# Cross attention of a perceiver: 32 batches written out instead of a loop over pairs

## What was changed

Each engine's 32 batches are written out one after the other with Python integers, so that all waits compare with constants and all addresses are constants. The loop and its register arithmetic go on SyncE, GpSimd, TensorE, ScalarE and VectorE, and so do the calls of `own_wait` in this stage. The instructions that compute, their order on each engine and the waits' meaning stay.

```diff
-def per_batch(eng, body):
-
-    body(0, 0, 0)
-    body(1, 0, 1)
-    with eng.Fori(1, B // 2 - 1) as pair:
-        for par in range(2):
-            body(pair * 2 + par, pair, par)
-    body(B - 2, B // 2 - 1, 0)
-    body(B - 1, B // 2 - 1, 1)
...
-                                 ins["ctxT"][:, bass.ds(b, 1), :].rearrange("(c p) b n -> p (c b) n", p=P)
+                                 ins["ctxT"][:, b:b + 1, :].rearrange("(c p) b n -> p (c b) n", p=P)
...
-                with sp.Fori(0, B // 2 - 1) as pair:
-                    for par in range(2):
-                        sp.wait_ge(values_done, pair * 2 + par + 1)
-                        sp.wait_ge(hide_ready, pair * 2 + par + 1)
-                        load(pair * 2 + par + 2, par)
+                for b in range(B - 2):
+                    sp.wait_ge(values_done, b + 1)
+                    sp.wait_ge(hide_ready, b + 1)
+                    load(b + 2, b % 2)
...
                     pe.wait_ge(ptlast_ready, b + 1)
-                    own_wait(pe, k)
                     pe.wait_ge(lastvg_ready, b + 1)
-                    own_wait(pe, k)
                     if seen(b, 1):
                         pe.wait_ge(heads_ready, b)
-                        own_wait(pe, k)
...
-                per_batch(pe, body)
+                for b in range(B):
+                    body(b, b // 2, b % 2)
...
-                        QT[:, :, bass.ds(b * S, S)].unsqueeze(2).broadcast_to([P, C, HG, S]),
+                        QT[:, :, b * S:b * S + S].unsqueeze(2).broadcast_to([P, C, HG, S]),
...
                         dve.wait_ge(scores_done, NG * b + g + 1)
-                        own_wait(dve, k)
```

More of the change, by code:

```diff
@@ L456, in load @@
                         sp.dma_start(mask[h * S:(h + 1) * S, par, :],
-                                     ins["mask"][bass.ds(b, 1), 0].rearrange("b q n -> (b q) n")
+                                     ins["mask"][b:b + 1, 0].rearrange("b q n -> (b q) n")
                                      ).then_inc(mask_loaded[par], 16)
@@ L485, in body @@
                         pool.wait_ge(masked_ready, NG * (b - 1))
-                    own_wait(pool, k)
                     nc.gpsimd.tensor_scalar(hide[:, par, :], mask[:, par, :], 0.0, MASKED,
@@ L492, in body @@
                         pool.wait_ge(av_done, b - 1)
-                    own_wait(pool, k)
-                    nc.gpsimd.tensor_copy(lastVg[:, par, :], lastV_by_group[:, bass.ds(b, 1), :].rearrange("g b d -> g (b d)")
+                    nc.gpsimd.tensor_copy(lastVg[:, par, :], lastV_by_group[:, b:b + 1, :].rearrange("g b d -> g (b d)")
                                           ).then_inc(lastvg_ready, 1)
-                per_batch(pool, body)
+                for b in range(B):
+                    body(b, b // 2, b % 2)
                 residual.gpsimd(pool)
@@ L659, in body @@
                         values_out(b + 2, par)
-                per_batch(act, body)
+                for b in range(B):
+                    body(b, b // 2, b % 2)
                 residual.scalar(act)
@@ L697, in attention_out @@
                     dve.wait_ge(heads_ready, b + 1)
-                    nc.vector.tensor_reduce(attnT[:, :, bass.ds(b * S, S)],
+                    nc.vector.tensor_reduce(attnT[:, :, b * S:b * S + S],
                                             heads[:, :, :, :].rearrange("p c h q -> p c q h"), AX.X, ALU.add
@@ L732, in body @@
                         shares(b + 1, 1 - par)
-                per_batch(dve, body)
+                for b in range(B):
+                    body(b, b // 2, b % 2)
                 dve.wait_ge(attn_ready, B)
```

## What the kernel has to compute

```python
def _L0_xattn_ref(q, k, v, mask, Wq, bq, Wk, bk, Wv, bv, Wo, bo):
    b = q.shape[0]                      # 32; q is 32 x 32 x 256, k and v are 32 x 257 x 256
    qh = (q @ Wq + bq).reshape(b, -1, H, HD).transpose(0, 2, 1, 3)
    kh = (k @ Wk + bk).reshape(b, -1, H, HD).transpose(0, 2, 1, 3)
    vh = (v @ Wv + bv).reshape(b, -1, H, HD).transpose(0, 2, 1, 3)
    scores = jnp.einsum('bhqd,bhkd->bhqk', qh, kh) / jnp.sqrt(jnp.float32(HD))
    scores = jnp.where(mask == 0, jnp.float32(-1000000000.0), scores)
    p_attn = jax.nn.softmax(scores, axis=-1)
    x = jnp.einsum('bhqk,bhkd->bhqd', p_attn, vh)
    x = x.transpose(0, 2, 1, 3).reshape(b, -1, H * HD)
    return x @ Wo + bo

x = x + _L0_xattn_ref(_layernorm(x), ctx_1024, ctx_1024, mask, ...)
# then local attention, experts, slot attention, causal attention, experts
```

## The kernel as it stood

| | before |
|---|---|
| time, median of 3 | 1463.31 us |
| profiled execution: time, span | 1463.72 us, 1461.9 us |
| instructions in the trace | 26283 |
| TensorE matmul busy | 1235.3 us (84%) |
| VectorE busy | 671.3 us (46%) |
| ScalarE busy | 546.1 us (37%) |
| GpSimd busy | 386.5 us (26%) |
| code brought in by DMA (queues q8 and q14) | 25 packets, 0.41 MB; 24 packets, 0.20 MB |
| 75 to 105 us, in the loop: TensorE busy, granted clock | 29.30 of 30 us, 1.00 |
| the same stretch: VectorE, ScalarE, GpSimd busy | 17.14, 16.77, 5.25 us |

### Its profile

The page is one execution under the profiler, slowest core; times in us unless marked ns, Lnnn a source line. Parts: engine busy times, 40 slices in busy tenths (PEclk is TensorE's granted clock), DMA queues, the critical chain, the costliest instruction groups (busy, mean ns, idle before and its releaser), DMA issues. The chain is left out here.

```text
span 1461.9 us, 26283 instructions
## 1 busy us (share of the span) xinstructions
PE 1235.3 (84%) x7816; PEld 962.8 (66%) x7817; DVE 671.3 (46%) x1852; ACT 546.1 (37%) x1581; POOL 386.5 (26%) x507
## 2 busy tenths in 40 slices
PE   5999999877678799991599999996998499999993
PEld 3777777646676699990244444443587488889893
DVE  3555555546874300006245454556375333334343
ACT  2555555512231344440334353532242044444441
POOL 3121211134521222224211111120373123333331
PEclk9999999978788899995599999998899589999997
DMA  6211111033001566652823030300000457888774
GB/s 209 59 43 52 45 50 48 22 120 111 0 0 37 178 199 200 199 165 61 268 79 116 0 115 1 114 1 1 0 1 1 132 167 241 234 230 229 255 241 128
DMA packets 105073, 159.06 MB, mean 109 GB/s; under 512 B 20376, under 2 KB 81722, under 8 KB 105024
## 3 DMA queue, kind: packets, MB, share of 16 engines
q1 hardware_dynamic: 100608, 146.39, 33.0%
q0 software_dynamic: 4416, 12.06, 2.4%
HBM read 149.20 MB, written 9.18 MB: 108 GB/s over the span
## 5 line engine op out<-in xcount | busy, mean ns | idle before, releaser
L1879 PE MATMUL ps<-e_xT,e_win 128*128 128x128 f32 x2208 | 260.3, 279 | 12.4 <-DMA e_bin<-in_L_ffn_bg_dram 7.2
L1879 PEld LDWEIGHTS ps<-e_xT,e_win 128*128 128x128 f32 x2208 | 256.9, 195 | 20.7 <-issue 19.2
L1890 PE MATMUL ps<-w_second,e_hT 128*128 x736 | 166.5, 379 | 0.0
L1890 PEld LDWEIGHTS ps<-w_second,e_hT 128*128 128x128 f32 x736 | 136.3, 190 | 16.6
L2064 DVE SCALAR_TENSOR_TENSOR e_hT<-e_tanh,e_gelu 128x128 f32<-128x128 f32 x184 | 58.5, 318 | 164.5 <-ACT e_tanh L1923 162.9
L1920 ACT ACTIVATE e_gelu<-ps,e_bin 128x128 f32<-128x128 f32 x184 | 67.6, 367 | 140.1 <-PE ps L1879 131.4
L1926 ACT ACTIVATE e_hT<-ps,e_bin 128x128 f32<-128x128 f32 x184 | 67.5, 367 | 90.9 <-PE ps L1879 78.4
L639 ACT ACTIVATE ca_probs<-ca_masked,ca_nbias 128x257 f32<-128x257 f32 x128 | 63.5, 498 | 70.7 <-DVE ca_nbias L714 70.7
L1764 POOL DMA_INDIRECT y_rows<-e_y,e_scatter_at x46 | 48.7, 1060 | 129.2 <-DVE e_y L2088 121.0
L2088 DVE TENSOR_TENSOR e_y<-ps,e_bout 128x256 f32<-128x256 f32 x23 | 9.8, 425 | 150.1 <-PE ps L1890 150.1
L710 DVE CUSTOM_DVE_ANT_0 ca_masked<-ps,ca_hide 128x257 f32<-128x257 f32 x128 | 49.4, 424 | 41.7 <-PE ps L545 41.7
(11 more groups left out here) (293 smaller groups left out, 2390.8 us busy)
## 6 DMA issues: line engine op xcount, KB each, us to landing
e_win<-in_L_ffn_W_dram SPq DMA_DIRECT2D x23, 1024.0 KB
e_win<-in_L_ffn_Wi_dram SPq DMA_DIRECT2D x23, 1024.0 KB, 8.5
e_win<-in_L_ffn_Wg_dram SPq DMA_DIRECT2D x23, 1024.0 KB, 9.5
ca_ctxT<-in_ctxT_dram SPq DMA_DIRECT2D x32, 257.0 KB, 2.8
sa_ctxT<-in_ctxT_dram SPq DMA_DIRECT2D x16, 514.0 KB, 4.1
w_second<-in_L_ffn_W_dram SPq DMA_DIRECT2D x8, 1024.0 KB, 12.4
sa_rows<-in_ctx_dram SPq DMA_DIRECT2D x32, 256.0 KB
w_second<-in_L_ffn_Wo_dram SPq DMA_DIRECT2D x8, 1024.0 KB, 12.6
```

Of the source, the lines that this page charges most:

```text
L1879: last = nc.tensor.matmul(ps[:, HB + n % 4, i * SLOT:(i + 1) * SLOT], w[:, par, c, n * P:(n + 1) * P], xT[:, c, :], start=c == 0, stop=c = ...
L1890: last = nc.tensor.matmul(ps[:, YB, 0:D], hT[:, par, n, :], k.w_second[:, one, n, :].rearrange("p e d -> p (e d)"), start=n == 0, stop=n = ...
```

## Timing with the edit

The kernel now needs 0.56% less time.

The kernel after takes 1452.94 us (median of seven runs, 1451.45 to 1455.59) against 1460.73 us for the kernel before on the same chip (1458.22 to 1464.41). The ratio is 0.9944 with a 95% interval of 0.9929 to 0.9960: 5.8 to 10.4 us are gained, 7.8 by the medians. The forecast was 1456.2 us, 7.1 us less than the 1463.3 then known.

What follows compares the result with a forecast made beforehand. TensorE was taken to bound the kernel where the change acts. Per pair, 0.17 us for the trip's end plus 2 x 0.17 for increments give 0.51 us; 14 trips gain 7.1 us: 1463.3 - 7.1 = 1456.2 us, between 1447 and 1464 us.

Steps and rivals of the forecast that it cites:

- TensorE's queue is what bounds: Middle of the cross attention: TensorE's idle time is short and due to issue; faster issue on ScalarE, GpSimd or SyncE buys nothing.
- The trip's end costs 0.17 us: TensorE, values' start to transposes' start: 1.94 us across a trip's end against 1.77 us within, 0.17 us more per pair.
- The increments ahead of the last-key products cost 0.17 us a batch: TensorE idles 0.17 us on issue where its semaphore increments stand; removing them gains 2 x 0.17 us a pair.
- Once TensorE gains 0.34 us, the softmax chain becomes the limit: VectorE's scaling of the probabilities ends 0.34 us before the transposes needing it; beyond that gain the softmax chain limits.
- VectorE's increments may bring the scores a little forward: VectorE's increments ahead of each mask step go, which may bring the scores' second half forward a little; no size given.
- Code that must be brought in: Written out batches: cold code at 3.2 us every second pair, 22 us lost, about 1478 us; slower by over 0.2%: 0.15.
- Nothing after the stage changes, and its gain should reach the end whole: Stages behind the cross attention: they stay unchanged, so the stage's whole gain, 7.1 us, should show in the kernel's time.

## Review

### Why the prediction was right in its size and half wrong in its reasons

**The measured outcome.** 7.8 us were gained (5.8 to 10.4), 7.1 us had been forecast, and the range held. The main cause: in the steady part of the cross attention a batch took 8.12 and 8.28 us in turn and takes 8.00 us now, 0.20 us less on average, 5.6 us over the 28 batches that had been in the loop. Before, the softmax chain (5.38 us from the scores' second half to scaled probabilities) plus TensorE's response to its end (0.13 us, and 0.34 us across the end of a trip) was longer than TensorE's own work in the same stretch, about 5.45 us. The change shortened both terms, the chain to 5.19 us, and TensorE's own work is the limit now. About 0.06 us more per batch went between the start of the transposes and the scores' second half, 2.61 and 2.57 us in turn before and 2.53 us now. With all increments put back into the written out kernel the chain was 5.34 us, so taking out the increments made up most of its shortening, more than VectorE's loop; with TensorE's alone put back it was 5.21 us.

**"TensorE's queue is what bounds": only half of it.** I took TensorE's idle time, which the profile puts down to issue, as proof that its own queue alone set the pace, and gave VectorE's loop and increments no price. With TensorE alone written out the kernel took 1456.65 us against 1464.16 us; with VectorE alone written out and rid of its increments, and TensorE's loop and increments kept, 1458.47 us against 1464.86 us. Either removes most of the excess, since both terms stand in one sum that must come under 5.45 us. Writing out ScalarE, GpSimd and SyncE beside VectorE added nothing to the period (8.05 and 8.08 us either way); that part held.

**"The trip's end costs 0.17 us": right.** From the values' start to the transposes' start TensorE took 1.94 us across a trip's end and 1.77 us within a trip. With four batches per trip instead of two each trip's end that is gone gave 0.16 us, and TensorE's response to the scaling is 0.34 us right after a trip's end and 0.14 us elsewhere, in the same kernel. At 0.16 to 0.20 us each, the 14 ends explain 2.2 to 2.8 us of the gain. The Trainium skill (Advanced Engine Details and Errata, Control Flow Timing) gives about 108 ns for a compare-and-branch and about 51 ns for a plain branch. The 0.20 us of response seen here are more than either, and register arithmetic for the loop's counter and the next wait may be part of them; no run takes these apart.

**"The increments ahead of the last-key products cost 0.17 us a batch": wrong.** This term was two thirds of the forecast, 2 x 0.17 of 0.51 us per pair. With TensorE's three increments put back into the written out kernel, the idle 0.16 us came back and the period stayed 8.00 us. The scores' second half, next in TensorE's queue, waits for VectorE's mask step, so time saved ahead of it turns into that wait: from the first to the second half it was 1.48 and 1.44 us in turn before, 1.48 us with TensorE alone written out and its increments gone, and 1.45 us in the kernel after. I read the idle time in front of one line, and didn't ask what the next line waits for. Nor did I look how often it occurs: the profile before lists it in 13 of the batches, 2.2 us in all, where I had counted 28 x 0.17 = 4.8 us. The increments alone were not taken out of the kernel with the loop.

**"Once TensorE gains 0.34 us, the softmax chain becomes the limit": turned round.** I measured the chain's slack from its end to the transposes and called all 0.34 us slack. They were TensorE's response at a trip's end. The chain was the limit already, and is no longer: its end is 0.28 us ahead of the transposes, and these follow on TensorE's own work.

**"VectorE's increments may bring the scores a little forward": undersized and unpriced.** With all increments put back into the written out kernel, VectorE's five among them, the period was 8.12 us and the time 1460.52 us against 1464.16 us before. They act at two places. Behind the second half of the scores the mask step starts 0.86 us after them with the increments and 0.70 us without; in the kernel before it was 0.90 us. With them the whole chain is 5.34 us and without them 5.19 us, and in the kernel before this chain was what TensorE waited for, above all at a trip's end. Behind the first half the mask step starts 0.12 us later with the increments (0.99 us against 0.87 us), but it was 0.90 us in the kernel before, which had them too: there the increment costs in the written out form what it didn't in the loop. Why stays open; VectorE's increments were not put back without GpSimd's.

**"Code that must be brought in": it came in and cost nothing.** 19 packets more were fetched (36 and 32 against 25 and 24), and no batch of the steady part deviates from 8.00 us by more than 0.01. (With all increments put back, and so still more code, one batch of 28 took 8.35 instead of 8.12 us; whether that was code is not known.) The 3.2 us of idle time at the first line behind the loop, which I used as the price of cold code, stand there just as long without a loop (3.1 us); meanwhile the matmuls of that line waited 2.8 us for VectorE. The Trainium skill (Advanced Engine Details and Errata, ISA Cache) says that code is held in lines of 16 KB; the packets of one queue fit that, with 0.59 MB in 36; those of the other, 0.26 MB in 32, are half as large.

**"Nothing after the stage changes, and its gain should reach the end whole": wrong.** In the profiles the last transposes of the stage start 6.2 us sooner, 284.36 instead of 290.54 us, but the local attention's first step on GpSimd only 4.3 us sooner: above all, the output projection took 9.92 us instead of 8.59 us, as the granted clock was at its lower level for longer. Then 2.4 us were gained in the local attention, which took 118.7 us instead of 121.1 us from there to its output projection. In the kernel before, a step of GpSimd begins 0.10 us ahead of one of VectorE there, and VectorE's takes 2.87 us; in the kernel after and in all six variants they begin together, and it takes 1.22 or 1.23 us.

**Why the sum came out.** Of the 7.1 us forecast, 4.8 us were put on increments that cost nothing. In their place came the shorter softmax chain, the transposes and scores that start sooner, and some 2 us beyond the batches: each of the variants gained 1 to 3 us more than its period says, which fits the 2.3 to 3.2 us that each saves in the local attention in the profiles. The order of two instructions there is nothing that the change aimed at, and it is read from one trace of the kernel before. So the right total is in good part luck.

### What to carry to other kernels

Idle time before an instruction is worth what the next instruction on that engine doesn't take back: look at what the next line in the queue waits for before you price it. Where an engine is busy to 98% and another engine's chain ends just ahead of it, measure both paths from the same start; when they are within a few tenths of a microsecond, the overhead of either one's loop and increments can be removed for most of the gain, and removing both doesn't add up. A hardware loop's end is paid as late response to the first wait of the next trip, so where code space allows, write the batches out, or put more of them into a trip, and do it first on the two engines that exchange the critical signal. An increment that stands between a wait and a step of the critical chain is worth taking out by itself: here putting the increments back lengthened a chain of 5.19 us by 0.15 us. And follow a gain of a few microseconds through the stages behind, as a small shift can change the order of two instructions there and cost or give as much again.

### What was not expected of the hardware

- A trip's end costs TensorE 0.20 us of response although its matmuls keep the array busy to 98%: the wait behind it is answered after 0.34 us instead of 0.14 us.
- An increment of a semaphore on TensorE, three times per batch, is free where the engine waits for data next (8.00 us with and without); those in VectorE's and GpSimd's queues, put back with them, brought the period to 8.12 us in the written out form and the softmax chain from 5.21 to 5.34 us.
- 28 batches of straight code on all engines, in the kernel after, ran with periods that agree to 0.01 us.
- A multiplication of 128 x 1024 on VectorE took 2.87 us when one on GpSimd had begun 0.10 us ahead of it, and 1.23 us when the two began together; GpSimd's then took 2.98 instead of 1.89 us.
- TensorE's clock, granted at its upper level (2.4 GHz, 1.00 in the windows) all through the batches, falls to the lower one (1.2 GHz) for a time at the end of this stage in every kernel. In the profile before it is 1.00 up to 290 us and 0.50 from 292 to 300 us, just after TensorE has waited 3.43 us for the last batch's scaling; after, it is 0.50 from 286 to 298 us, behind a wait of 3.27 us. The output projection began at 292.59 instead of 298.66 us, but took 9.92 us instead of 8.59 us, as more of it ran at the lower level: part of the gain was given back at once.
